# Expert pairs of a flamingo block: one silu and two gating products for both blocks, semaphores counted by pairs

### What is the reference?

```python
# xf: (4096, 256), E = 8, F_MOE = 176, top-2 routing
probs = softmax(xf @ gate_w.T); top_p, top_i = top_k(probs, 2)
h1 = einsum('nc,efc->enf', xf, expert_fc1)
h2 = einsum('nc,efc->enf', xf, expert_fc2)
h = silu(h1) * h2
out_e = einsum('enf,ecf->enc', h, expert_proj)
y = einsum('ne,enc->nc', combine, out_e)      # combine holds top_p at top_i
# y = y + sigmoid(xf @ shared_gate_w.T) * shared(xf)
```

### What does the change do?

The silu and the two products of a pair are each one instruction over both blocks (a view over two PSUM banks) in place of one for each block. Three semaphores' counts change with it: `b_silu` and `b_hidden` now count pairs, and ScalarE waits for `up_done` of the pair's second block. TensorE waits once, ahead of both blocks' first product, for the gating of the pair before.

```diff
--- before.py
+++ after.py
@@ -1268,10 +1268,9 @@
                     act.activation(xbt_h[:, q, :, :], ps[:, 0, :].rearrange("p (b c) -> p b c", b=2), ACT.Copy
                                    ).then_inc(xb_high, 1)
                 if there(m, 1):
-                    for b in range(2):
-                        act.wait_ge(up_done, m * 2 + (b - 1))
-                        wait_for(act, b_hidden, m * 2 + (b - 3))
-                        act.activation(silu_b[:, b, :], ps[:, 2 + b, 0:F_MOE], ACT.Silu).then_inc(b_silu, 1)
+                    act.wait_ge(up_done, m * 2)
+                    wait_for(act, b_hidden, m - 1)
+                    act.activation(silu_b[:, :, :], ps[:, 2:4, 0:F_MOE], ACT.Silu).then_inc(b_silu, 1)
                 if there(m, 2):
                     act.wait_ge(b_turned, m - 1)
                     wait_for(act, b_done, m - 3)
@@ -1536,11 +1535,10 @@
                     close(BEFORE - 1, BEFORE - 1)
                 if there(m, 1):
                     wait_for(dve, b_turned, m - 2)
-                    for b in range(2):
-                        dve.wait_ge(b_silu, m * 2 + (b - 1))
-                        dve.tensor_tensor(hb_tok[:, 1 - q, b, 0:F_MOE], ps[:, 2 + b, F_MOE:F2], silu_b[:, b, :], ALU.mult)
-                        dve.tensor_tensor(hb_tok[:, 1 - q, b, P + HALF:P + HALF + FB], ps[:, 2 + b, F_MOE + P:F2],
-                                          silu_b[:, b, P:F_MOE], ALU.mult).then_inc(b_hidden, 1)
+                    dve.wait_ge(b_silu, m)
+                    dve.tensor_tensor(hb_tok[:, 1 - q, :, 0:F_MOE], ps[:, 2:4, F_MOE:F2], silu_b[:, :, :], ALU.mult)
+                    dve.tensor_tensor(hb_tok[:, 1 - q, :, P + HALF:P + HALF + FB], ps[:, 2:4, F_MOE + P:F2],
+                                      silu_b[:, :, P:F_MOE], ALU.mult).then_inc(b_hidden, 1)
                 if there(m, 2):
                     turned = ps[:, 4, :].rearrange("p (b c) -> p b c", b=2)
                     dve.wait_ge(b_high, m - 1)
@@ -1692,8 +1690,8 @@
                 if there(m, 1):
                     r = (q + 1) % 2
                     pe.wait_ge(xb_low, m)
+                    wait_for(pe, b_hidden, m - 1)
                     for b in range(2):
-                        wait_for(pe, b_hidden, m * 2 + (b - 3))
                         cols = bass.ds(experts[0][2 * q + 4 + b] * F2, F2)
                         for kc in range(KC):
                             part = slice(kc * P, (kc + 1) * P)
@@ -1703,7 +1701,7 @@
                 if there(m, 2):
                     if isinstance(m, int) and m == 2:
                         pe.wait_ge(sh_taken, BEFORE * GT)
-                    pe.wait_ge(b_hidden, m * 2 - 2)
+                    pe.wait_ge(b_hidden, m - 1)
                     wait_for(pe, b_low, m - 2)
                     for b in range(2):
                         for i in range(2):
@@ -1729,7 +1727,7 @@
 
             pair_steps(step, PE_PAIRS, 1)(pe)
 
-            pe.wait_ge(b_hidden, 2 * PAIRS)
+            pe.wait_ge(b_hidden, PAIRS)
             for n in range(BEFORE, NG):
                 group(n)
```

### What does the profiler show before the change?

The page is one execution under the profiler, slowest core; times in us unless marked ns, Lnnn a source line. Parts: engine busy times, 40 slices in busy tenths (PEclk is TensorE's granted clock), DMA queues, the critical chain, the costliest instruction groups (busy, mean ns, idle before and its releaser), DMA issues. The chain is left out here.

```text
span 1130.5 us, 27443 instructions
## 1 busy us (share of the span) xinstructions
PE 1082.4 (96%) x8498; PEld 957.9 (85%) x8499; DVE 829.3 (73%) x1718; ACT 681.0 (60%) x2324; POOL 683.8 (60%) x881
## 2 busy tenths in 40 slices
PE   4799999999999999999999999869999999999997
PEld 3698889888888888888888889757877899998886
DVE  5778887888888788878888887746545655663667
ACT  5676776677677767766776777623344455554322
POOL 3577777778778777777787787730777000002775
PEclk9799999999999999999999999968999999999999
DMA  8011121112112111211121122035687444445664
GB/s 287 33 60 49 45 82 43 48 52 72 45 46 65 59 48 43 81 43 48 53 71 47 43 69 75 25 109 180 209 262 244 122 131 130 130 136 174 211 209 147
DMA packets 103136, 113.72 MB, mean 101 GB/s; under 512 B 10153, under 2 KB 90418, under 8 KB 102706
## 3 DMA queue, kind: packets, MB, share of 16 engines
q1 hardware_dynamic: 89650, 87.89, 24.8%
q0 software_dynamic: 6144, 16.79, 4.5%
q10 hardware_dynamic: 7296, 8.46, 2.5%
HBM read 62.76 MB, written 50.33 MB: 100 GB/s over the span
## 5 line engine op out<-in xcount | busy, mean ns | idle before, releaser
L394 ACT ACTIVATE sq_junk<-qk 128x128 bf16<-128x128 f32 x640 | 188.9, 298 | 57.0 <-DVE qk L536 56.8
L1207 POOL DMA_INDIRECT ex_all<-sorted_y,slot x64 | 66.9, 1045 | 177.3 <-DMA sorted_y<-raw_p 158.1
L338 POOL TENSOR_TENSOR rnorm<-meansq,neg_half 128x4 f32<-128x4 f32 x160 | 161.5, 1010 | 12.6
L62 PE MATMUL yb<-wo_h,ot_h 128*128 128x256 f32 x512 | 154.8, 302 | 0.0
L64 PE MATMUL yb<-wo_h,ot_l 128*128 128x256 f32 x512 | 144.2, 282 | 0.0
L63 PE MATMUL yb<-wo_l,ot_h 128*128 128x256 f32 x512 | 144.0, 281 | 0.0
L343 POOL TENSOR_TENSOR qk<-qk,rnorm 128x512 f32<-128x512 f32 x128 | 133.2, 1040 | 10.0
L523 DVE TENSOR_TENSOR qt_l<-turn,qt_h 128x512 f16<-128x512 f32 x128 | 85.6, 689 | 63.6 <-ACT qt_h L484 63.4
L394 ACT ACTIVATION_READ_ACCUMULATOR sq_junk<-qk 128x1 f32 x640 | 121.1, 189 | 0.0
L320 POOL TENSOR_TENSOR probs<-probs,row_max 128x512 f32<-128x512 f32 x64 | 68.9, 1077 | 86.2 <-DVE row_max L560 86.2
L536 DVE TENSOR_TENSOR qk<-work,bias 128x512 f32<-128x512 f32 x160 | 106.0, 679 | 17.6 <-PE work L64 17.6
(11 more groups left out here) (217 smaller groups left out, 3450.3 us busy)
## 6 DMA issues: line engine op xcount, KB each, us to landing
sorted_x<-zeros SPq DMA_DIRECT2D x32, 288.0 KB, 2.8
raw_p<-sorted_x SPq DMA_DIRECT2D x36, 256.0 KB, 2.8
sorted_y<-raw_p SPq DMA_DIRECT2D x36, 256.0 KB, 2.2
xt<-in_x_dram SPq DMA_DIRECT2D x32, 128.0 KB, 2.2
ct<-in_ctx_dram SPq DMA_DIRECT2D x32, 128.0 KB, 2.2
xr<-in_x_dram SPq DMA_DIRECT2D x32, 128.0 KB, 2.0
x_scratch<-x SPq DMA_DIRECT2D x32, 128.0 KB, 1.7
x_scratch<-xn SPq DMA_DIRECT2D x32, 128.0 KB, 1.8
```

Of the source, the lines that this page charges most:

```text
L62: eng.matmul(out, stat_hi, mov_hi, start=first, stop=False)
L338: pool.tensor_tensor(rnorm[:, s], meansq[:, s], neg_half[:, s], ALU.pow).then_inc(rn_ready, 1)
L394: ins_ = act.activation(sq_junk[:, col:col + HD], qk[:, col:col + HD], ACT.Square, scale=1.0 / QK_GAIN, accum_out=sumsq[:, 4 * j + h:4 * j ...
L1207: pool.indirect_dma_start(picked[:, t, s, :], None, sorted_y, bass.IndirectOffsetOnAxis(ap=slot[:, s, t:t + 1], axis=0)).then_inc(y_in[t / ...
```

### How long did it take before?

| | before |
|---|---|
| median of 3 runs (lowest to highest) | 1130.74 us (1130.63 to 1130.84) |
| profiled execution: its own time / its span | 1132.29 us / 1130.5 us |
| granted TensorE clock, mean of the span | 0.978 |
| TensorE matmul busy | 1082.4 us (96%) |
| VectorE busy | 829.3 us (73%) |
| ScalarE busy | 681.0 us (60%) |
| silu of one block (line 1274), 72 instructions | 317 ns each |
| first gating product of one block (line 1541), 72 instructions | 342 ns each |

### What was predicted before the run?

The prediction took TensorE to bound the kernel where the change acts, so savings on VectorE and ScalarE counted for nothing. It summed 1130.74 + 0.1 (the grown last wait) to 1130.8 us, range 1129.7 to 1131.8.

### What happened to the run time?

The kernel needs nearly the same time, 0.29% more.

With the change the kernel takes 1134.47 us (median of 8 runs, 1133.67 to 1136.21) against 1131.14 us before (8 runs, 1130.53 to 1131.61): a ratio of 1.0029, 95% interval 1.002 to 1.0038. The change makes it slower by 0.29%, some 3.3 us.

The account below looks back on a forecast made before the run.

Parts of the forecast that it names:

- the last wait of the pairs: Where the pairs run out: the last turn's exposed 0.53 us wait for VectorE may grow by 0.1 to 0.2 us, once.
- What bounds the pairs: Middle of the pairs: TensorE busy all 20 us, VectorE 12.25, ScalarE 11.73; work taken from these two does not shorten the time.
- The costs of the joint instructions: Gating of each pair: joint silu an estimated 0.46 us, products 0.54 and 0.25 us, so gating ends near 955.43, not 955.04.
- No pair should wait: TensorE's next first product starts at 955.98, gating ends near 955.43: 0.55 us are left, so no pair waits for gating.
- The dropped wait of TensorE: One TensorE wait fewer for each pair: the records show no gap that dropping it could close.
- The strongest way to slower: Two-bank instructions far dearer than estimated: gating 0.2 us later than TensorE needs it, over 36 pairs, adds 7 us, giving 1138 us.

### Why was the prediction wrong?

It forecast no change, 1130.8 us, with a range to 1131.8; the change makes the kernel 3.3 us slower (1134.47 against 1131.14 us).

The main cause is that the gating of a pair (its silu and two products) ends later, because nothing of it starts before block 1's product is done. Measured between the starts of the same instructions in the traces before and after, it costs 1.65 us in the first steps (up to the transposition of the second pair's gated result) and 0.2 us at the last pair's first product, where nothing hides it, and 0.1 us in the last wait of the pairs. Another 1.45 us go where TensorE's instruction stream enters its loop of six steps, ahead of step 6, and where it turns, that is goes back to the loop's head, ahead of steps 12, 18, 24 and 30.

- *What bounds the pairs.* The forecast held that TensorE bounds them and that time saved on the others is worth nothing. Right: in 20 us of the middle, at the full granted clock, TensorE was busy for all of it before and for 19.88 us after, and the 16 us that VectorE and ScalarE save together in the kernel brought nothing.
- *The costs of the joint instructions.* Right: an estimated 0.46, 0.54 and 0.25 us for the silu and the two products, measured 0.464, 0.525 and 0.247 us. The gating was to end 0.55 us before TensorE needs it. It ends 0.41 or 0.49 us before it in alternate steps of the middle. A product that does wait starts no sooner than 0.25 us after the gating's end, which the forecast left out; even so TensorE waits for the gating in no step of the middle.
- *"No pair should wait".* This step failed, and it is the main error. The 0.55 us were read in the middle of the pairs, where a turn (transposition) of an earlier pair's gated result, the last product of a still older pair and a turn of a later pair's tokens lie between two first products. In the first steps all or part of this work does not exist yet, and the gating is exposed: two waits went from 0.22 and 0 us to 1.04 and 0.59 us, and the first steps take 1.65 us longer. The last pair's first product has no turn of tokens ahead of it, and it starts 0.24 us after the gating's end and 0.2 us late. With pairs 0 to 2 alone gated block by block and the rest joint the kernel took 1132.85 us, 0.12% over before in place of 0.29%. With the gating of before and only TensorE's wait put ahead of both blocks, the first steps took 0.9 us longer. So about half of the 1.65 us is the wait of block 0's product for the gating of block 1, and the rest the later end of the gating.
- *Spare time of the array taken for spare time of the instruction stream.* The forecast put this cost at nothing, without naming it. The end of the gating also lets TensorE's instruction stream go on, and every six pairs the stream has the turn of its loop ahead of it, with 16 register loads. At the last three turns the first matmul behind them, a turn of tokens, came 4.28 to 4.30 us after the gating's end, at each with a pause of 0.3 us in which TensorE waited for no semaphore. The kernel before had 4.54 us there and no pause; where no loop's turn stands between, the change has 4.02 or 4.10 us. The first turn, also 0.3 us longer than before, and 0.15 us at the loop's entry make it 1.45 us in the middle. With the gating joint and TensorE's program as before, smaller pauses stayed (0.84 us in sum). With only the products joint (4.31 us) the last three turns had none, and with TensorE's program of the change but the gating of before they had none either. With the loads put behind the four matmuls of the turn of tokens, the pause ahead of these was gone and a smaller one stood behind them. With 28 loads in place of 16 one pause grew to 1.2 us. That the stream cannot pass its wait before the gating ends, and then needs this time, is argued and not traced; it fits all of these but the size of the pauses at the loop's first turn, where the kernel before pauses too, and at its entry. What makes up the rest of the time beside the loads was not measured.
- *The last wait of the pairs.* The forecast was that the last turn's wait of 0.53 us for VectorE may grow by 0.1 to 0.2 us. Right: it is 0.62 us, and the last interval is 0.10 us longer. The other 0.2 us of the loss at the end are the exposed gating told above.
- *The dropped wait of TensorE.* The forecast was that it gives nothing. Right as far as the runs can tell: joint gating with all the old waits took a ratio of 1.0026 to before, the whole change 1.0029. In the traces the old program is 0.4 us better (3.0 against 3.4 us lost); with it the gating ends 0.51 us ahead of its use in the middle, and 0.41 or 0.49 us without. Why that is was not followed up.
- *The strongest way to slower.* It named instructions dearer than estimated, and 0.2 us of waiting for each of 36 pairs. They were not dearer, and the loss lies in the first steps, at the entry and the four turns of a loop, and at the end.

### What carries over to other kernels?

Two operations made one save their own engine's time and take away the overlap with the engine that feeds them; where the other engine sets the pace, ask only when the last result is there (here 16 us were saved on two engines, and 3.3 us lost). Read the spare time not only in the middle of a pipeline but in its first and last steps, where fewer pairs are in flight, and compare a wait's release with everything that the instruction stream still has to do before the next loop's turn, register loads included, not only with the next matmul. The traces could be cut by the starts of one instruction that comes once a pair; that found 3.4 us among 1130, where TensorE's busy share was 96% before and after.

### What did the runs show of the hardware?

- A view over two PSUM banks costs ScalarE and VectorE nothing visible. The silu takes 464 ns for 352 elements a lane, where 317 ns for 176 in one bank and 0.59 us for a copy of 512 in one bank give an estimated 0.46 us. The product takes 525 ns for 352, where 341 ns for 176 and 198 ns for 48 in one bank give an estimated 0.54 us.
- Where TensorE waited for VectorE's gating, its product started 0.24 or 0.25 us after the gating's end, in the kernel before as well as after.
- A wait that is met 0.41 to 0.51 us before TensorE's array needs it can still cost time, if the turn of a loop follows: 4.25 to 4.30 us passed from the end of the gating to the first matmul behind each of the last three turns, with 16 register loads ahead of it, and an estimated 0.077 us more for each further load (one interval of 4.26 us grew to 5.18 us with 12 more loads, in a loop that was also twice as long). TensorE waited for no semaphore in these pauses: there were 0.40 us between two matmul starts with 16 loads, and 1.29 us with 28. The Trainium skill, in "Advanced Engine Details and Errata", section "Sequencer Loop", says that the sequencer carries out control instructions itself and that engine instructions can be read and queued meanwhile. If register loads go by this rule, they should not hold up the matmuls behind them; the growth by 0.92 us speaks against that, and the measurement decides. The same section of the Trainium skill puts the wait for a semaphore at the engine instruction. If it were there alone, a wait met 0.4 us early should not matter; here it did, and again the measurement decides.
- TensorE's clock can fall on a wait in the middle of the kernel. In the profile of the kernel with pairs 0 to 2 gated block by block and the rest jointly, the first pair's tokens landed late and TensorE stood for 3.27 us, and its granted clock was then 0.50, the lower of the two levels, for over 4 us. In the 2 us ahead of the window in which it fell, TensorE had been busy for 0.56 us. The windows of 2 us (length, then busy time and instructions of TensorE, its weight loads, VectorE, ScalarE and GpSimd, granted clock, DMA share, GB/s):

```profile
880.00:882.00 2.00, 0.56 (x5) 0.36 (x4) 1.86 (x4) 1.01 (x3) 0.00 (x0) 1.00 0.31 82
882.00:884.00 2.00, 0.17 (x1) 0.17 (x2) 0.00 (x1) 0.00 (x0) 0.00 (x0) 0.65 0.57 188
884.00:886.00 2.00, 2.00 (x10) 2.00 (x11) 0.39 (x1) 0.60 (x1) 0.00 (x0) 0.50 0.00 0
886.00:888.00 2.00, 2.00 (x12) 2.00 (x11) 0.30 (x1) 0.00 (x0) 0.00 (x0) 0.50 0.47 131
888.00:890.00 2.00, 2.00 (x13) 2.00 (x12) 0.76 (x2) 0.60 (x1) 0.00 (x0) 0.65 0.26 33
```

That execution took 1135.95 us, where the median of its kernel is 1132.85. In the profiles of before and after the same wait was 1.62 and 1.25 us, and the clock stayed at 1.00. How late the transfer lands seems to be an accident of the run and not of the change. It may be one reason why single runs of one kernel differ by 3 us and more, which no trace here shows, and it is why the first steps are compared from the second turn of tokens on.
